# Attention scores and row maxima as 64x64 quarter-array matmuls in a convolution and self-attention kernel

**Profile.** How to read it: one execution, slowest core, us unless ns; L and a number is a source line. 1 busy time by engine, 2 the same in 40 slices (tenths; PEclk the granted TensorE clock), 3 DMA queues, 4 the chain that set the end, 5 groups by cost and what they waited for, 6 DMA issues and landing times.

```text
span 4966.0 us, 99353 instructions
## 1 busy us (share of the span) xinstructions
PE 4860.9 (98%) x29256; PEld 1498.9 (30%) x29256; DVE 3484.9 (70%) x4017; ACT 2942.5 (59%) x3577; POOL 4026.1 (81%) x1920
## 2 busy tenths in 40 slices
PE   8996999999999999999999999999999999999999
PEld 4453222323232322323232322323232322323222
DVE  2335877777777777777777777777777777777772
ACT  4552566666566665666666665666566665666665
POOL 1000889898989998898899998898899998898997
PEclk9997899999999999999999999999999999999999
DMA  4212101101010101101010101101010101101000
GB/s 152 94 65 54 31 21 30 28 19 40 21 40 22 40 19 31 28 19 40 21 40 22 40 19 31 28 19 41 20 42 21 40 19 31 28 21 28 15 13 16
DMA packets 177384, 167.35 MB, mean 34 GB/s; under 512 B 95200, under 2 KB 170304, under 8 KB 174528
## 3 DMA queue, kind: packets, MB, share of 16 engines
q1 hardware_dynamic: 176832, 160.70, 12.7%
HBM read 110.64 MB, written 49.99 MB: 32 GB/s over the span
## 4 chain that ended last, share of the span: by engine, by line
PE 96%; DVE 2%; issue 1%; DMA 0%; ACT 0%; POOL 0%; SPq 0%; POOLq 0%; DVEq 0%; ACTq 0%
PE bank L642 50%; PE ring L628 17%; PE ring L605 11%; PE bank L595 7%; PE ring L532 7%; PE bank L577 2%; DVE maxes L912 1%; PE bank L532 1%; PE bank L583 1%; PE bank L569 1%; POOL sums L517 0%; DMA wv<-in_w_v 0%; DVE small L852 0%; DVE xbuf L895 0%; ACT v L771 0%
## 5 line engine op out<-in xcount | busy, mean ns | idle before, releaser
L517 POOL TENSOR_TENSOR sums<-sums,big 128x896 f32<-128x896 f32 x1792 | 3779.4, 2109 | 287.9 <-POOL sums L517 223.5
L912 DVE TENSOR_REDUCE maxes<-ring 128x2 f32<-128x896 f32 x2800 | 3037.5, 1090 | 1110.9 <-PE ring L605 1095.3
L793 ACT ACTIVATE big<-ring 128x896 f32<-128x896 f32 (+1 forms) x2800 | 2567.9, 917 | 1722.6 <-PE ring L628 1678.5
L642 PE MATMUL bank<-big,v 128*64 128x448 f32 x11200 | 2727.9, 566 | 0.0
L628 PE MATMUL ring<-qT,kT 51*128 51x448 bf16 x5600 | 1022.4, 362 | 23.0 <-issue 17.9
L605 PE MATMUL ring<-kT,qT 48*128 48x448 bf16 x5600 | 1009.1, 357 | 21.1 <-DVE maxes L912 19.5
L628 PEld LDWEIGHTS ring<-qT,kT 51*128 51x128 bf16 x5600 | 268.6, 93 | 1890.1 <-issue 1614.2
L642 PEld LDWEIGHTS bank<-big,v 128*64 128x64 f32 x11200 | 556.3, 135 | 791.6 <-issue 791.3
L517 POOL TENSOR_TENSOR sums<-big 128x896 f32<-128x896 f32 x112 | 233.2, 2082 | 217.7 <-ACT big L793 217.0
L605 PEld LDWEIGHTS ring<-kT,qT 48*128 48x128 bf16 x5600 | 331.6, 93 | 108.8 <-DVE maxes L912 42.1
L595 PE MATMUL bank<-big,ones 128*32 128x448 f32 x3136 | 361.2, 544 | 0.0
(11 more groups left out here) (67 smaller groups left out, 800.8 us busy)
## 6 DMA issues: line engine op xcount, KB each, us to landing
xbuf<-in_x SPq DMA_DIRECT2D x18, 1568.0 KB, 6.7
big<-inverse_rows SPq DMA_DIRECT2D x224, 112.0 KB, 3.0
out<-xbuf SPq DMA_DIRECT2D x112, 224.0 KB, 2.0
xbuf<-in_x SPq DMA_DIRECT2D x98, 224.0 KB, 2.5
conv_rows<-big SPq DMA_DIRECT2D x16, 784.0 KB, 3.3
big<-conv_rows SPq DMA_DIRECT2D x15, 784.0 KB, 5.4
qT<-part_rows SPq DMA_DIRECT2D x64, 98.0 KB
part_rows<-part SPq DMA_DIRECT2D x48, 112.0 KB
```

Of the source, the lines that this page charges most:

```text
L517: nc.gpsimd.tensor_tensor(acc, sl[0] if n == 0 else acc, sl[-1], ALU.add).then_inc(pool_added, 1)
L642: m = nc.tensor.matmul(pv[CH * b:CH * b + CH, 0:CW], v[parity(p)][:, j, CH * b:CH * b + CH], probs[:, j, b, :], start=(j == 0), stop=(j == ...
L793: nc.scalar.activation(slot(j, rows), ring[2 * s % RING][0:rows, :, 0:CW], ACT.Exp).then_inc(exp_done, 1)
L912: nc.vector.tensor_reduce(maxes[0:rows, :, j, c], ring[slot][0:rows, :, 0:CW], AX, ALU.max).then_inc(reduced, 1)
```

**Starting point.**

- median of 3 runs: 4967.58 us (4964.35 to 4968.24)
- profiled execution: 4968.04 us, span 4966.0 us, granted TensorE clock 0.984
- PE busy: 4860.9 us (98%), 29256 matmuls
- PEld busy: 1498.9 us (30%), 29256 weight loads
- DVE / ACT / POOL busy: 70% / 59% / 81%
- chain that ended last: PE 96%; L642 50%, L628 17%, L605 11%

**Task.**

```python
def _L1_conv_ref(x, Wq, bq, Wk, bk, Wv, bv, gamma):
    b, c, h, w = x.shape
    xf = x.reshape(b, c, h * w)
    q = jnp.einsum('oc,bcn->bon', Wq, xf) + bq[None, :, None]   # 8 channels
    k = jnp.einsum('oc,bcn->bon', Wk, xf) + bk[None, :, None]
    v = jnp.einsum('oc,bcn->bon', Wv, xf) + bv[None, :, None]
    att = jax.nn.softmax(jnp.einsum('bcn,bcm->bnm', q, k), axis=-1)
    out = jnp.einsum('bcm,bnm->bcn', v, att)
    return gamma[0] * out.reshape(b, c, h, w) + x
```

**Patch.** Each of the two matmuls of `score` and of `tile` (one per image, 51 or 48 rows by 128 columns of weights) becomes two, of 64 columns of weights each, whose results go to partitions 0 to 63 and 64 to 127 of the same bank. The moving operand of 448 columns is the same for both halves. The waits ahead of them become instructions of their own (`wait_apart`, which adds an increment of a semaphore that nothing waits for).

```diff
             def tile(p, m, slot):
                 j, c = divmod(m, CHUNKS)
                 if m == 0:
-                    pe.wait_ge(parts_in, at(p, PARTS_IN, PARTS_IN))
-                for b in range(2):
-                    lo = CH * b
-                    t = nc.tensor.matmul(ring[slot][:, b, 0:CW], qT[parity(p)][lo:lo + TERM_ROWS, 128 * j:128 * j + 128],
-                                         kT[parity(p)][lo:lo + TERM_ROWS, c * CW:(c + 1) * CW], start=True, stop=True)
+                    wait_apart(pe, parts_in, at(p, PARTS_IN, PARTS_IN))
+
+                for h in range(2):
+                    for b in range(2):
+                        lo = CH * b
+                        q = 128 * j + 64 * h
+                        t = nc.tensor.matmul(ring[slot][64 * h:64 * h + 64, b, 0:CW], qT[parity(p)][lo:lo + TERM_ROWS, q:q + 64],
+                                             kT[parity(p)][lo:lo + TERM_ROWS, c * CW:(c + 1) * CW], start=True, stop=True)
                 t.then_inc(tile_ready, 1)
...
                 elif s == 0:
-                    pe.wait_ge(exp_done, at(p, STEPS))
+                    wait_apart(pe, exp_done, at(p, STEPS))
...
                 else:
-                    pe.wait_ge(reduced, at(p, STEPS, BASE + s - 2 + LEAD + 1))
-                for b in range(2):
-                    lo = CH * b
-                    m = nc.tensor.matmul(ring[slot][:, b, 0:CW], kT[par][lo:lo + SCORE_ROWS, 128 * j:128 * j + 128],
-                                         qT[par][lo:lo + SCORE_ROWS, c * CW:(c + 1) * CW], start=True, stop=True)
+                    wait_apart(pe, reduced, at(p, STEPS, BASE + s - 2 + LEAD + 1))
+
+                for h in range(2):
+                    for b in range(2):
+                        lo = CH * b
+                        k = 128 * j + 64 * h
+                        m = nc.tensor.matmul(ring[slot][64 * h:64 * h + 64, b, 0:CW], kT[par][lo:lo + SCORE_ROWS, k:k + 64],
+                                             qT[par][lo:lo + SCORE_ROWS, c * CW:(c + 1) * CW], start=True, stop=True)
                 m.then_inc(scores_ready, 1)
```

More of the change, by code:

```diff
@@ L613, in score @@
                 if j == 0:
-                    pe.wait_ge(shift_ready, at(p, 32 * CHUNKS, 32 * (c + 1)))
+                    wait_apart(pe, shift_ready, at(p, 32 * CHUNKS, 32 * (c + 1)))
                 if s == 0 and is_first(p):
@@ L618, in score @@
                 elif s == 0:
-                    pe.wait_ge(exp_done, at(p, STEPS))
+                    wait_apart(pe, exp_done, at(p, STEPS))
                 elif s == 1:
-                    pe.wait_ge(reduced, at(p, STEPS, BASE + LEAD - 1))
+                    wait_apart(pe, reduced, at(p, STEPS, BASE + LEAD - 1))
                 elif p[0] is None and p[1] == PAIRS - 1 and s - 2 + LEAD >= STEPS:
-                    pe.wait_ge(exp_done, at(p, STEPS, s - 2))
+                    wait_apart(pe, exp_done, at(p, STEPS, s - 2))
                 else:
-                    pe.wait_ge(reduced, at(p, STEPS, BASE + s - 2 + LEAD + 1))
-                for b in range(2):
-                    lo = CH * b
-                    m = nc.tensor.matmul(ring[slot][:, b, 0:CW], kT[par][lo:lo + SCORE_ROWS, 128 * j:128 * j + 128],
-                                         qT[par][lo:lo + SCORE_ROWS, c * CW:(c + 1) * CW], start=True, stop=True)
+                    wait_apart(pe, reduced, at(p, STEPS, BASE + s - 2 + LEAD + 1))
[5 more added lines that the diff above has]
+                                             qT[par][lo:lo + SCORE_ROWS, c * CW:(c + 1) * CW], start=True, stop=True)
                 m.then_inc(scores_ready, 1)
@@ L654, in body @@
                             if s == 0:
-                                pe.wait_ge(reduced, at(p, STEPS, BASE + LEAD))
+                                wait_apart(pe, reduced, at(p, STEPS, BASE + LEAD))
                             else:
```

**Forecast.** TensorE was taken to bound the stage. Starts of 0.02 us for the scores and 0.02 us for the tile, less 0.01 us, gave 0.03 us x 2800 = 75 us, about 5040 us, range 4860 to 5170.

**After the run.** The kernel now needs 1.1% more time.

The kernel with quarters took 5020.19 us (5019.27 to 5020.90, 4 runs) against 4967.91 us: the ratio is 1.0106, 95% interval 1.0094 to 1.0119. It is 52 us slower, 1.1%, and clear of the noise. The profiled execution has a span of 5017.7 us at a granted clock of 0.985 (before 4966.0 us at 0.984), so the clock is no part of it.

The account below looks back on a forecast made before the run.

Parts of the forecast that it names:

- Four quarters run side by side: Scores and tile on TensorE: the four quarter matmuls overlap as pairs already did, so no array time is won or lost.
- tail of about 6000 us: Slow side, scores and tile: quarters that share rows run one after the other, 0.19 us twice a step; no own chance.
- Each added matmul costs 10 ns of start: Scores and tile: some 10 ns per added start, so 0.02 us for each of the two, 0.04 us a step.
- at most 0.01 us: Matmul pairs before the change: the second matmul starts at most 0.01 us behind the first, from 0.35 or 0.36 us spans.
- What is added is the number of matmuls: Score and tile lines: the added cost is 5600 matmuls and weight loads on each, some 10 ns of start for each.
- ScalarE's turn: Exponentials between scores and tile: scores end 0.02 us later, 0.11 us before the load hides little; 0.01 us taken off.
- The separate waits are hidden: Waits ahead of scores and tile: as separate instructions they sit in time that TensorE spends streaming; no term in the sum.
- The way to the faster side: Around the products with V: cheaper changes of shape save 0.045 us a step, for 4840 us; no chance of its own.

**Why the prediction was right on the sign and too high on the size.**

**Main cause.** The kernel is 52 us slower (5020.19 for 4967.91 us) because TensorE, which bounds the attention stage, hands over from group to group more slowly in each of some 2800 steps. A group is the matmuls of one score, one tile or one step's products with V, and the distance is from the first start of one group to the first start of the next: 13 ns more from score to tile (39.5 us in sum), 7 ns more from tile to the products with V (19.1 us), 2 ns less from there to the next score (7.1 us back). The first belongs to the quarter shape: with only two quarter matmuls in a group, in both of the pairings that were run, it stays at 213 ns where two matmuls of 128 columns have 200. The second belongs to the number of matmuls: with two quarters instead of four it goes back from 291 to 284 ns. The 2 ns less come with the scores in quarters: 903 or 902 ns in every kernel that has them, 905 in every one that has not.

Why the hand-over between two groups of quarters takes 13 ns more isn't settled. The weight loads of 64 columns take 103 ns and those of 128 columns 93 ns, but the trace speaks against late weights: in 1255 of 2754 steps of the change all four loads of the tile had ended before its first matmul started, by 70 ns in the median, and the distance is 213 ns there too.

**Four quarters run side by side, so array time is neither won nor lost: right.** The four matmuls of a group start within 10 ns, and 11200 more of them add 55 us of busy time. The tail of about 6000 us, in which quarters that share rows run one after the other, did not occur: with the quarters of one image alone, which share their rows, the two started 3 ns apart.

**Each added matmul costs 10 ns of start: too high.** The bound "at most 0.01 us", read off two-digit rows, was used as the price. The starts are 3.4 ns apart, so two added ones cost 7 ns and not 20. That is what tile to products shows, 7 ns. The prediction had 20 ns for each of the two groups, less 10, so 30 ns a step in all; 18 ns and 52 us were measured. Its product is off as well: 0.03 us in 2800 steps are 84 us and not 75, so its own terms give about 5052 us and not 5040. That slip brought the forecast nearer to the 5020.19 us by luck.

The Trainium skill, TensorE: Matmul & The Clock Gate, section "Measured speedup vs the span model", puts the overhead of a further tile in a packed group at about 4 ns. The trace agrees: the four quarters of a group start over 10 ns, 3.4 ns apart.

**What is added is the number of matmuls: wrong for two thirds of the loss.** As many matmuls and loads in the old shape (128 weight columns, half of the moving columns each) took 4978.03 us, 12 us above before, of which the separate waits alone make 9. In that kernel score to tile is 202 ns and tile to products 287. The number of matmuls started side by side explains the 7 ns from tile to products but not the 13 ns from score to tile. The nearness of the total owes something to this: a start mis-sized upwards and a shape cost left out lie on opposite sides. That part is luck.

**ScalarE's turn changes the sum, with 0.01 us a step taken off: wrong, though small.** The scores end later, so the exponentials end later, and the tile needs the PSUM buffer that they empty; this could only add time, yet the term was subtracted. The slack was measured from the exponential's end to the weight load (0.11 us); the load starts 113 or 114 ns after that end in the commonest steps, before and after, so that stretch holds no slack. But then it waits: it stands 75 ns ahead of its matmul before and 77 ns after in the commonest steps, while 31 ns is enough where a load is late. So there were about 45 ns of slack, and score to tile is 213 ns with the change whether the exponential ended 60 ns before the score's start or 25 ns after it. It is longer on that account in some 60 of 2754 steps, where the exponential ended over 75 ns after; before the change there were some 50 of these.

**The separate waits are hidden: right for the usual step, not quite in the sum.** With the waits separated and the matmuls as before, the kernel took 4975.50 us against 4966.27. The separated waits leave all three medians as they were (200, 284 and 905 ns), and cost 9 us through a few longer waits (1.0016, interval 1.0007 to 1.0025). How much of the change's 52 us is theirs is not shown: in its trace the distances from score to tile that are over 100 ns longer than the median hold 3 us more than before.

**The way to the faster side, changes of shape made cheaper because all are 64 columns wide: did not happen.** Tile to products went up, and products to score fell by 2 ns only. The quarters still change shape twice a step around the products, as before.

Two readings of the kernel before were off without bearing on the sum: score to tile is 0.20 us and was also used as 0.19, and TensorE's busy tenths are 9 from the fifth slice on, with 6 in the fourth.

What the halves of the change show is more than the change itself. With quarters for the scores alone the kernel took 5329.48 us, for the tiles alone 5318.07 us: one more change of shape between score and tile in each step takes the hand-over from 200 to 316 or 293 ns, and the whole step from 1389 to 1512 or 1511 ns. In the trace the tile's weight load then starts only with its matmul, 0.31 or 0.29 us after the scores, where it otherwise starts while the scores stream. The load isn't held by ScalarE, whose exponential had ended over 300 ns before in the usual steps. The Trainium skill, TensorEngine Tiling (Array Packing), section "Key Properties", says that "Changing tiling mode (not just tile) drains the TensorE". The trace agrees in what it shows: across an added change the weight load doesn't start under the stream in the usual steps, and the hand-over there is 93 to 116 ns longer.

**What to carry to other kernels.**

Splitting matmuls that already run side by side into more of the same total width won no array time here and cost about 3.4 ns for each added start, and 13 ns more at the hand-over between two groups of quarters. Keep neighbouring groups of matmuls in one array shape: one more change of shape in a step cost some 120 ns, and the next weights were not loaded under the stream. So change all neighbours together or none. Before a bound read off rounded rows becomes a term of a sum, read the finer starts from the trace.

**What was not expected of the hardware.**

- Changing half costs about seven times as much as changing both: 363 and 352 us for scores or tiles alone, 52 us together.
- Two quarter matmuls hand over to the next two in 213 ns, two matmuls of 128 columns in 200 ns, with the same 448 columns streamed, and it does not matter whether the two share rows or columns. Weights that are loaded early don't shorten it.
- One added change of shape costs the same in both orders, 123 and 122 ns a step, though the distances take it up differently (116 and 9 ns more, or 93 and 29).
- Doubling the number of matmuls by halving their moving columns, 224 for 448, is nearly free: 202 for 200 ns and 287 for 284 ns.
